# Band attention: key and query loads spread over two queues and over the steps, scores in four PSUM banks with one exp, maxima in two banks

### Which function is being tuned?

```python
def _L1_attn_ref(x, w_qkv, b_qkv, w_out, b_out):    # x is (2, 2048, 256), H = 16, HD = 16
    qkv = x @ w_qkv + b_qkv
    qkv = qkv.reshape(b, s, 3, H, HD).transpose(2, 0, 3, 1, 4)
    q, k, v = (qkv[0], qkv[1], qkv[2])
    band = jnp.abs(idx[:, None] - idx[None, :]) <= 64
    scores = jnp.einsum('bhqd,bhkd->bhqk', q, k) * SCALE + where(band, 0.0, -inf)
    attn = jax.nn.softmax(scores, axis=-1)
    out = jnp.einsum('bhqk,bhkd->bhqd', attn, v)
    return out.transpose(0, 2, 1, 3).reshape(b, s, D) @ w_out + b_out

xn = layernorm(x); s = _L1_attn_ref(xn, ...); g = silu(_L1_ffn_ref(xn, ...))
x = x + s * g
```

### What was edited?

- `load_rows` sends one load (one side, one third of the rows) instead of six. SyncE sends side 0, ScalarE side 1.
- The first group's early parts of keys and queries are sent first on both queues, then the rest of both.
- SyncE sends its six loads of group g + 2 one at a time, load k once TensorE has made the scores of 2k + 2 steps of group g. ScalarE sends its six after the exp of every second step. Group 1 is sent at the stage's start.
- The second scores go into four banks, both sides of a step in one pair of banks; one exp of 1,024 columns takes the place of two of 512, and one semaphore count stands for a step instead of two.
- The maxima's scores have two banks instead of three.
- The values of group g + 1 and the outputs are sent in another order among these loads.

```diff
-    BANKS = 3
+    BANKS = 2
-    LOADS = 2 * 2 * len(HALVES_ROWS)
+    PARTS = 2 * len(HALVES_ROWS)
+    LOADS = 2 * PARTS
...
-        ps_s = n.ps("ps_s", BANKS * CH)
+        ps_s = n.ps("ps_s", 4 * CH)
         ps_a = n.ps("ps_a", BANKS * CH)
...
+        def load_rows(eng, side, which, tile, g, t0, t1, third, done):
...
+            row, k_part, q_part = third
+            r0 = side * SIDE + row
...
+            eng.dma_start(dst[:, :, t0:t1], src).then_inc(done, DMA)
+
+        def load_first(eng, side):
+            for which, tile, split in ((1, K, EARLY_K), (0, Q, EARLY_Q)):
+                for third in HALVES_ROWS:
+                    load_rows(eng, side, which, tile, 0, 0, split, third, kq_early)
+            for which, tile, split in ((1, K, EARLY_K), (0, Q, EARLY_Q)):
+                for third in HALVES_ROWS:
+                    load_rows(eng, side, which, tile, 0, split, T, third, kq_loaded[0])
+
+        def load_next(eng, side, g, k):
+            which, tile = (1, K) if k % 2 == 0 else (0, Q)
+            load_rows(eng, side, which, tile, g, 0, T, HALVES_ROWS[k // 2], kq_loaded[g % BUFS])
...
+            def prefetch(g, k):
+                if g + 2 < NG:
+                    wait_apart(sp, s_ready, KT * g + 2 * k + 2, passed)
+                    load_next(sp, 0, g + 2, k)
+
+            load_first(sp, 0)
             load_v(sp, 0)
             store_maxima(0)
-            load_group(1)
+            for k in range(PARTS):
+                load_next(sp, 0, 1, k)
             load_v(sp, 1)
             for g in range(NG):
-                if g + 2 < NG:
-                    if g > 0:
-                        wait_apart(sp, s_ready, 2 * KT * g, passed)
-                    load_group(g + 2)
+                if g > 0:
+                    store_output(NCH * g - 2)
+                prefetch(g, 0)
                 store_maxima(2 * g + 1)
                 if g > 0:
-                    store_output(NCH * g - 2)
                     store_output(NCH * g - 1)
-                    if g + 1 < NG:
-                        wait_apart(sp, pv_done, KT * g, passed)
-                        load_v(sp, g + 1)
+                for k in range(1, PARTS - 1):
+                    prefetch(g, k)
+                store_output(NCH * g)
                 if g + 1 < NG:
                     store_maxima(2 * g + 2)
-                store_output(NCH * g)
+                prefetch(g, PARTS - 1)
                 store_output(NCH * g + 1)
+                if 0 < g < NG - 1:
+                    wait_apart(sp, pv_done, KT * g, passed)
+                    load_v(sp, g + 1)
...
-            def exponential(s, side):
+            def exponential(s):
...
-                act.wait_ge(s_ready, 2 * s + side + 1)
+                act.wait_ge(s_ready, s + 1)
...
-                bank = ((2 * s + side) % BANKS) * CH
-                scores = ps_s[:, bank:bank + CH].rearrange("p (r q) -> p r q", r=PAIR)
-                nc.scalar.activation(prob[:, s % RING, side, :, first:last], scores[:, :, first:last], ACT.Exp,
-                                     scale=scale).then_inc(exp_done, 1)
+                bank = (s % 2) * 2 * CH
+                scores = ps_s[:, bank:bank + 2 * CH].rearrange("p (r q) -> p r q", r=G)
+                nc.scalar.activation(prob[:, s % RING, :, :, first:last].rearrange("p z r q -> p (z r) q"),
+                                     scores[:, :, first:last], ACT.Exp, scale=scale).then_inc(exp_done, 1)
...
-            load_rows(act, 0, Q, 0, 0, EARLY_Q, kq_early)
+            load_first(act, 1)
...
+            for k in range(PARTS):
+                load_next(act, 1, 1, k)
             for s in range(STEPS + LAG):
                 if s < STEPS:
-                    exponential(s, 0)
-                    exponential(s, 1)
+                    exponential(s)
+                    g, k = s // KT, s % KT // 2
+                    if s % 2 == 1 and k < PARTS and g + 2 < NG:
+                        load_next(act, 1, g + 2, k)
...
-                if u >= BANKS:
-                    pe.wait_ge(exp_done, u - BANKS + 1)
+                if side == 0 and s >= 2:
+                    pe.wait_ge(exp_done, s - 1)
...
-                    o = (u % BANKS) * CH + slot * WIN
+                    o = ((s % 2) * 2 + side) * CH + slot * WIN
...
-                last_mm.then_inc(s_ready, 1)
+                if side == 1:
+                    last_mm.then_inc(s_ready, 1)
```

More of the change, by code:

```diff
@@ L1261, in phase_attend_band @@
         block = ctx.enter_context(nc.Block())
-        def load_rows(eng, which, tile, g, t0, t1, done):
+        def load_rows(eng, side, which, tile, g, t0, t1, third, done):
             b, f0, base = g // NG2, (g % NG2) * G * C, (g % BUFS) * LONG
[L1266 to L1272, removed]
+            row, k_part, q_part = third
+            r0 = side * SIDE + row
+            dst = f32(tile[r0:r0 + C, base:base + LONG]).rearrange("c (s t) -> c s t", s=PAIR)
+            src = S["halves"][which, b:b + 1, k_part if which else q_part, f0:f0 + G * C, t0:t1].rearrange(
+                "o (s z c) t -> z c (o s) t", s=PAIR, z=2)[side]
+            eng.dma_start(dst[:, :, t0:t1], src).then_inc(done, DMA)
[9 more added lines that the diff above has]
+            load_rows(eng, side, which, tile, g, 0, T, HALVES_ROWS[k // 2], kq_loaded[g % BUFS])
         def load_v(eng, g):
@@ L1278, in _ @@
         def _(sp):
-            def load_group(g):
-                load_rows(sp, 1, K, g, 0, T, kq_loaded[g % BUFS])
-                load_rows(sp, 0, Q, g, 0, T, kq_loaded[g % BUFS])
             def store_maxima(h):
@@ L1298, in store_output @@
                              o_out[:, cc % 2].rearrange("p a h c -> p a (h c)")).then_inc(o_stored[cc % 2], DMA)
-            load_rows(sp, 1, K, 0, 0, EARLY_K, kq_early)
-            load_rows(sp, 1, K, 0, EARLY_K, T, kq_loaded[0])
-            load_rows(sp, 0, Q, 0, EARLY_Q, T, kq_loaded[0])
+            def prefetch(g, k):
[3 more added lines that the diff above has]
+            load_first(sp, 0)
             load_v(sp, 0)
             store_maxima(0)
-            load_group(1)
+            for k in range(PARTS):
+                load_next(sp, 0, 1, k)
             load_v(sp, 1)
             for g in range(NG):
-                if g + 2 < NG:
-                    if g > 0:
-                        wait_apart(sp, s_ready, 2 * KT * g, passed)
-                    load_group(g + 2)
+                if g > 0:
+                    store_output(NCH * g - 2)
+                prefetch(g, 0)
                 store_maxima(2 * g + 1)
                 if g > 0:
-                    store_output(NCH * g - 2)
                     store_output(NCH * g - 1)
-                    if g + 1 < NG:
-                        wait_apart(sp, pv_done, KT * g, passed)
-                        load_v(sp, g + 1)
+                for k in range(1, PARTS - 1):
+                    prefetch(g, k)
+                store_output(NCH * g)
                 if g + 1 < NG:
                     store_maxima(2 * g + 2)
-                store_output(NCH * g)
+                prefetch(g, PARTS - 1)
                 store_output(NCH * g + 1)
+                if 0 < g < NG - 1:
+                    wait_apart(sp, pv_done, KT * g, passed)
+                    load_v(sp, g + 1)
             store_output(NCH * NG - 2)
@@ L1332, in mask @@
                 lo, hi, first, last = window(s % KT)
-                pool.wait_ge(exp_done, 2 * (s + 1))
+                pool.wait_ge(exp_done, s + 1)
                 left = prob[:, s % RING, :, :, first:P].rearrange("p z s q -> p (z s) q")
@@ L1483, in scores @@
             def scores(s, side):
-                g, kt, u = s // KT, s % KT, 2 * s + side
+                g, kt = s // KT, s % KT
                 lo, hi, first, last = window(kt)
```

### What does the profiler show before the change?

The page is one execution under the profiler, slowest core; times in us unless marked ns, Lnnn a source line. Parts: engine busy times, 40 slices in busy tenths (PEclk is TensorE's granted clock), DMA queues, the critical chain, the costliest instruction groups (busy, mean ns, idle before and its releaser), DMA issues. The chain is left out here.

```text
span 2756.7 us, 45211 instructions
## 1 busy us (share of the span) xinstructions
PE 2313.4 (84%) x15128; PEld 1295.4 (47%) x15128; DVE 1831.5 (66%) x3165; ACT 1467.6 (53%) x2211; POOL 444.2 (16%) x647
## 2 busy tenths in 40 slices
PE   4677699999999999999999996899996844658788
PEld 2555233333333333333333331688885732434468
DVE  2554899999999999999999980233334633556536
ACT  2343177777777777777777775122222302434443
POOL 0000000000000000000000000233332002434445
PEclk9799599999999999999999998899998955666689
DMA  3777800401304022040220000342423986766355
GB/s 111 244 264 237 98 4 9 62 3 34 37 7 62 3 37 34 7 62 3 40 31 7 16 3 24 89 122 68 114 69 102 360 176 94 108 99 99 71 161 158
DMA packets 202936, 229.57 MB, mean 83 GB/s; under 512 B 71904, under 2 KB 142432, under 8 KB 197536
## 3 DMA queue, kind: packets, MB, share of 16 engines
q1 hardware_dynamic: 193216, 220.43, 35.3%
q0 software_dynamic: 5728, 5.00, 0.8%
q10 hardware_dynamic: 3840, 2.04, 0.6%
HBM read 129.28 MB, written 96.73 MB: 82 GB/s over the span
## 5 line engine op out<-in xcount | busy, mean ns | idle before, releaser
L930 DVE TENSOR_REDUCE a_maxes<-a_ps_a 128x2 f32<-128x1024 f32 x1024 | 1202.5, 1221 | 113.7 <-PE a_ps_a L1043 108.9
L994 ACT ACTIVATE a_prob<-a_ps_s 128x512 f32<-128x512 f32 (+1 forms) x1376 | 1036.0, 805 | 373.4 <-PE a_ps_s L1069 367.7
L1069 PE MATMUL a_ps_s<-a_Q,a_K 50*128 50x512 f32 x2048 | 594.4, 454 | 90.7 <-ACT a_prob L994 88.8
L1043 PE MATMUL a_ps_a<-a_K,a_Q 48*128 48x512 f32 x2048 | 552.0, 454 | 30.0 <-DMA a_Q<-s_halves 15.5
L1081 PE MATMUL a_ps_o<-a_prob,a_V 128*32 128x512 f32 x4096 | 549.8, 609 | 0.1
L1069 PEld LDWEIGHTS a_ps_s<-a_Q,a_K 50*128 50x128 f32 x2048 | 279.1, 185 | 510.1 <-ACT a_prob L994 459.7
L1043 PEld LDWEIGHTS a_ps_a<-a_K,a_Q 48*128 48x128 f32 x2048 | 246.0, 189 | 229.8 <-issue 103.5
L1356 DVE CUSTOM_DVE_ANT_0 a_scratch<-a_ps_a,k_mask 128x256 f32<-128x256 f32 (+1 forms) x512 | 179.6, 411 | 188.5 <-PE a_ps_a L1464 188.5
L1414 ACT ACTIVATE a_prob<-a_ps_s 128x512 f32<-128x512 f32 (+1 forms) x256 | 135.9, 582 | 271.1 <-PE a_ps_s L1496 268.7
L888 POOL DMA_DIRECT2D a_Q<-a_m_parts x128 | 64.5, 504 | 1288.3 <-DVE a_m_parts L922 1284.9
L1496 PE MATMUL a_ps_s<-a_Q,a_K 50*128 50x256 f32 (+1 forms) x512 | 124.8, 386 | 101.4 <-DMA a_Q<-a_m_parts 101.2
(11 more groups left out here) (175 smaller groups left out, 2352.8 us busy)
## 6 DMA issues: line engine op xcount, KB each, us to landing
s_halves<-p_parts SPq DMA_DIRECT2D x64, 512.0 KB, 5.0
a_K<-s_halves SPq DMA_DIRECT2D x84, 256.0 KB, 9.6
s_xT<-p_xT SPq DMA_DIRECT2D x64, 256.0 KB, 4.3
s_v<-p_v_out SPq DMA_DIRECT2D x64, 256.0 KB, 3.7
c_xT<-s_xT SPq DMA_DIRECT2D x64, 256.0 KB, 4.8
a_Q<-s_halves SPq DMA_DIRECT2D x186, 64.0 KB, 10.7
a_Q<-s_halves SPq DMA_DIRECT2D x42, 256.0 KB, 20.4
s_cT<-p_cT SPq DMA_DIRECT2D x32, 256.0 KB, 3.5
```

The costliest lines, as they stand in the source:

```text
L930: nc.vector.tensor_reduce(maxes[:, :, slot, qt, kc], ps_a[:, o:o + 2 * CH].rearrange("p (z k) -> p z k", z=2), AX.X, ALU.max).then_inc(a_d ...
L994: nc.scalar.activation(prob[:, ring:ring + len(t), :].rearrange("p r q -> p (r q)"), ps_s[:, bank:bank + len(t) * CH], ACT.Exp, scale=scal ...
L1043: last = nc.tensor.matmul(ps_a[:, o + side * CH:o + (side + 1) * CH], Q[rows, q0:q0 + P], K[rows, k0:k0 + CH], start=True, stop=True)
L1069: last = nc.tensor.matmul(ps_s[:, bank + x * CH:bank + (x + 1) * CH], K[rows, k0:k0 + P], Q[rows, q0:q0 + CH], start=True, stop=True)
```

### How long did it take before?

| what | value |
|---|---|
| median of three runs | 2753.65 us |
| the profiled execution, its own time | 2758.34 us |
| span of the profiled execution | 2756.7 us |
| PE busy | 2313.4 us (84%) |
| DVE busy | 1831.5 us (66%) |
| ACT busy | 1467.6 us (53%) |
| POOL busy | 444.2 us (16%) |

### What was predicted before the run?

The prediction took the band stage to be bound by waits for transfers, small maxima transfers queued behind bursts of loads. 2753.65 - 91 us of waits + 20 us given back = about 2683 us, range 2645 to 2725.

### Faster or slower?

New time over old: 0.9707, so faster.

| | before | after |
|---|---|---|
| median of four runs | 2754.7 us | 2678.65 us |
| lowest to highest | 2750.7 to 2766.91 us | 2666.17 to 2680.62 us |
| span of the profiled execution | 2756.7 us | 2676.2 us |
| first row load to last second score | 2226.06 to 2642.4, 416.3 us | 2221.34 to 2561.0, 339.7 us |

The ratio is 0.9707, 95% interval 0.9665 to 0.975. The band stage is 416.3 - 339.7 = 76.6 us shorter, and its first load goes out 4.7 us earlier; the spans differ by 80.5 us.

The account below looks back on a forecast made before the run.

Parts of the forecast that it names:

- some 159 us of idle TensorE: Band stage, first row load to last score: TensorE waits 101.8 us for maxima's rows, 57.5 us for key and query rows.
- first 15 to 30 us of loading: Start of the band stage: this much waiting for the first loads was to stay after the change.
- The gain of 91 us: Band stage waits removed: 76 us, three quarters of 101.8 for maxima's rows, plus 15 of 57.5 for key and query rows.
- The 20 us given back: Band stage losses set against the gain: 15 us for loads keeping pace with computation, 5 us for two maxima banks.
- the sum: Forecast arithmetic for the whole kernel: 2753.65 - 91 + 20 = about 2683 us.
- Fifteen us: Band stage: 15 us lost because a group's 4.2 MB, 31 to 36 us of transfer, must keep pace with computation.
- The 5 us for two banks of maxima: Maxima's scores in the band stage: two banks couple TensorE to VectorE, 2.0 us a step, perhaps 5 us lost.
- a row of sixteen small DMAs that lasted 43.09 us: SyncE's queue in the band stage: sixteen small maxima transfers begun at 2295.61, said to take 43.09 us to send.
- busy for 18.82 to 20.00 us of 20 once a burst is gone: Band stage windows: TensorE does 2.34 us of work in 20 while a burst drains, 18.82 to 20.00 afterwards.
- The rival for a slower time: Band stage, queues always filled: sixteen halves wait 11.3 us each, 181 us; about 2804 us; slower by over 0.2%: chance 0.07.

### Why was the prediction right?

**What bounded the stage.** The prediction read some 159 us of idle TensorE in the band stage as waits for transfers, above all for the maxima's rows: eight small DMAs each half group, which stood behind a burst of twelve 256 KB loads of keys and queries. That holds, and the loads' spacing is the main cause of the result: the waits for the maxima's rows fell from 101.2 to 24.3 us and those for key and query rows from 56.7 to 34.8 us, and the stage became 76.6 us shorter (416.3 to 339.7 us). With the new load order alone, and banks and exp as before, the kernel took 2680.93 us; the full change took 2678.65 us and the kernel before 2754.7 us. The prediction also said that the stage's first 15 to 30 us of loading would stay, and they did: the first wait was 30.5 us before and 29.3 us after. Some 13.5 us of that wait lay ahead of the first row load (it began at 2212.6 us, the load at 2226.06), so the 159 us were not all inside the stage as the prediction bounds it; TensorE was idle there for 148.2 us. As both kernels have this piece, the difference is not touched.

**Which part of the load order.** The prediction named two at once, loads sent one at a time and half of them on ScalarE's queue. The runs separate them. Paced, but all from SyncE behind the stage's start: 2687.92 us, with an interval that overlaps the full change's, and a stage of 339.7 us, as in the full change. Everything of the change and both queues, but in bursts at the group's start: 2771.34 us, ratio 1.0039, with 93.0 us of waits for the maxima and a stage of 435.7 us. So the spacing over time pays, and neither the second queue nor any other part of the change is a substitute for it. A burst on one queue, moved behind the first of the group's two sets of maxima, took 2728.92 us: the place gives some 32 us, and spacing gives about 41 us more, because the second set still meets the burst (50.8 us of waits after the stage's start, 16.0 with pacing).

The Trainium skill, page "DMA: Bandwidth & Descriptors", section "Issuing engines are not separate DMA queues", says that DMAs from ScalarE, SyncE and GpSimd run on the same 16 DMA engines and interleave, and that several issuers only save issuing time. The burst on two queues agrees with it: 93.0 us of waits, no gain.

**The gain of 91 us.** It was the sum of 76 us of waits for the maxima and 15 us for rows. Measured: 101.2 - 24.3 = 76.9 and 56.7 - 34.8 = 21.9, together 98.8 us.

**The 20 us given back.** 98.8 us less waiting made the stage 76.6 us shorter, so 22.2 us were given back, near the 20 of the sum. But they are made up otherwise than the sum said: some 10 us are other idle time (TensorE's idle time fell by 88.6 us and not by 98.8), and some 12 us are longer busy time for the same matmuls (268.8 us before, 280.4 after, although the mean granted clock rose from 0.62 to 0.68). What lengthened the busy time these runs do not show. That the total came out near 20 is partly luck. Fifteen us were put down to loads that must keep pace: leaving sixty of them out took 18 to 21 us off by the times and 32.4 us off the one profiled stage, at or above the forecast, but little of that is waiting. In the 200 us from 2300 us on, idle TensorE time fell only from 15.4 to 9.8 us while the granted clock rose from 0.78 to 0.92; in the whole stage idle time fell by 5 us and busy time by 27.4. The loads' small gaps and the lower clock go together; which of the two came first these runs do not tell.

**The 5 us for two banks of maxima.** The sum took some 5 us for TensorE held up by VectorE when the maxima's scores have two banks. The wait was there, and larger: TensorE's weight loads stood 13.8 + 12.2 us for VectorE, against 4.8 + 5.3 us with the new loads and three banks, and its matmuls 14.2 us (5.4 + 8.8) against 3.5 (1.2 + 2.3) in the kernel before, which is about the 10 us of other idle time above. But the four banks of scores took another one away at the same time: a wait for the exp of 38.6 us (34.5 us in the kernel before) fell to 2.3 us, though time without a named releaser rose from 27.4 to 58.2 us. The prediction had only the loss in its sum and left the wait for the exp out. Together the two moved nothing that could be measured: banks and exp alone, with the old loads, gave 2759.94 us, ratio 1.0006 (0.9978 to 1.0034), and the new loads took a stage of 339.7 us with them and 338.8 us without. That interval is wide enough to hold a net 5 us; the runs neither show it nor exclude it. It is the weakest step of the sum, and a small one.

**Two rows read wrongly.** The prediction took a row of sixteen small DMAs that lasted 43.09 us as the time to send them. The timeline merges neighbours of one kind: this row held two sets of eight, and the time between them, in which TensorE stood still for 19.53 us waiting for the first set and the next maxima did not exist yet. After the change a set of eight takes 5.43 to 6.9 us. The prediction also said that TensorE is busy for 18.82 to 20.00 us of 20 once a burst is gone; in the window with 20.00 us the DMA share was still 0.65, so what had ended there was the wait for the maxima and not the traffic. The sum used neither number.

**The rival for a slower time.** It said that the maxima of all sixteen half groups would be waited for, 11.3 us each, once both queues were always filled. In the changed kernel the queues were not always filled: the DMA share from 2300 to 2500 us was 0.78, and from 2320 us on four waits for the maxima's rows together took 8.5 us.

### What carries over to other kernels?

Look at what is queued ahead of a small transfer that the computation waits for, and space the bulk loads over the steps that have time for them; a second queue beside an unspaced burst gave nothing here. A buffer that is free at once is no reason to fill it at once: the question is when the data is needed and what else must pass meanwhile. Before PSUM banks are moved from one user to another, read both users' waits: here one wait of 38.6 us went, others came, and no change of the time could be measured.

### What was not expected of the hardware?

Bursts over two queues were slightly slower than the kernel before with its bursts on one (ratio 1.0039, 1.0012 to 1.0065), although each queue held half of them and TensorE's waits for transfers were 24 us shorter (93.0 + 40.6 against 101.2 + 56.7). TensorE's busy time in that stage was higher, too, 295.10 us of 436 at a mean granted clock of 0.60, where the burst kernel with the same banks and one queue had 275.19 us of 424 at 0.65. These are one execution each; whether the clock is the cause was not tried.

The start of the stage hardly profited. The second scores began 2275.1 - 2221.34 = 53.8 us after the first load, against 2265.4 - 2226.06 = 39.3 us before. The likely reason is that ScalarE sends its share of group 1, six loads of 256 KB, ahead of the first maxima. SyncE sent those maxima 27 us before the second scores began where ScalarE had sent its share of groups 1 and 2 (2254.91 to 2281.5), 21 us before where it had sent that of group 1 (2253.81 to 2275.1), and 7 us before in the kernel before, where it had sent neither (2258.52 to 2265.4). By these three traces a small transfer on one queue comes late when bulk is queued on the other. But the first steps that need group 1 began 2284.13 - 2221.34 = 62.8 us after the first load and 2292.71 - 2226.06 = 66.7 us before the change, so that the order at the start mattered by 4 us only.
